# The last stage of a two-layer graph kernel: statistics instructions on VectorE, scale-and-offset normalising on ScalarE

**Profiler page.** The page is one execution under the profiler, slowest core; times in us unless marked ns, Lnnn a source line. Parts: engine busy times, 40 slices in busy tenths (PEclk is TensorE's granted clock), DMA queues, the critical chain, the costliest instruction groups (busy, mean ns, idle before and its releaser), DMA issues.

```text
span 1865.6 us, 57175 instructions
## 1 busy us (share of the span) xinstructions
PE 983.1 (53%) x16034; PEld 859.2 (46%) x16034; DVE 1397.6 (75%) x2830; ACT 910.5 (49%) x2752; POOL 1313.3 (70%) x1274
## 2 busy tenths in 40 slices
PE   0447786777777699377641545454444399200000
PEld 0335675666666588255541445454444388200000
DVE  2458999999989799899941545455554499599997
ACT  0387676766666433277763332323333233555552
POOL 0777777777775288555547777777777477788886
PEclk9878888888888899665675666666666699655555
DMA  2234555445554333265543444444444343233332
GB/s 58 43 70 113 127 123 128 121 115 121 121 120 107 94 99 99 84 204 202 199 148 78 100 108 102 106 103 105 110 100 114 78 107 101 69 106 102 107 107 83
DMA packets 278209, 204.37 MB, mean 110 GB/s; under 512 B 94470, under 2 KB 246461, under 8 KB 278142
## 3 DMA queue, kind: packets, MB, share of 16 engines
q1 hardware_dynamic: 235774, 165.84, 31.0%
q0 software_dynamic: 25088, 25.74, 8.0%
q10 hardware_dynamic: 17280, 11.99, 2.5%
HBM read 125.32 MB, written 77.73 MB: 109 GB/s over the span
## 4 chain that ended last, share of the span: by engine, by line
POOL 35%; issue 22%; DVE 21%; DMA 5%; ACT 5%; DVEq 4%; PE 3%; POOLq 2%; SPq 2%; ACTq 1%
POOL work L542 20%; POOL acc L294 9%; POOL work L501 3%; DMA work<-in_x 2%; DVE work L928 2%; DVE work L993 2%; DVEq L289 2%; DVE work L1001 2%; DVE acc L1045 2%; DVE onehot L872 2%; DVE work L1040 1%; DVE work L1003 1%; DVE work L929 1%; DVE work L939 1%; DVE acc L987 1%
## 5 line engine op out<-in xcount | busy, mean ns | idle before, releaser
L1096 PE MATMUL bank<-steprow,onehot 128*128 128x65 bf16 (+1 forms) x14208 | 589.0, 207 | 323.0 <-DVE onehot L872 267.5
L1096 PEld LDWEIGHTS bank<-steprow,onehot 128*128 128x128 bf16 x14208 | 557.2, 107 | 355.3 <-DVE acc L294 188.7
L501 POOL DMA_INDIRECT work<-in_x,idx_now x392 | 428.3, 1093 | 164.5 <-issue 113.2
L542 POOL DMA_INDIRECT work<-hs_dram,idx_now x392 | 381.1, 972 | 133.6 <-issue 119.2
L294 POOL TENSOR_TENSOR acc<-acc,work 128x260 f32 (+1 forms) x240 | 194.7, 811 | 111.0 <-ACT work L657 51.5
L719 ACT ACTIVATE work<-work,ewe 128x64 f32<-128x64 f32 x392 | 98.9, 335 | 309.0 <-DMA work<-hs_dram,idx_now 309.0
L900 DVE TENSOR_TENSOR work<-work 128x520 f32<-128x520 f32 x98 | 67.8, 691 | 235.7 <-ACT work L599 235.7
L893 DVE TENSOR_SCALAR onehot<-node_of,rel 128x512 bf16<-128x512 bf16 x480 | 233.5, 564 | 12.1 <-PE bank L1096 11.9
L872 DVE TENSOR_SCALAR onehot<-node_of,rel 128x512 bf16<-128x512 bf16 x704 | 233.6, 374 | 0.0
L294 DVE TENSOR_TENSOR acc<-acc,bank 128x260 f32 (+1 forms) x352 | 148.0, 420 | 62.9 <-issue 54.0
L657 ACT ACTIVATE work<-bank 128x260 f32<-128x260 f32 (+1 forms) x240 | 91.1, 386 | 163.8 <-PE bank L1096 113.5
(11 more groups left out here) (176 smaller groups left out, 1830.6 us busy)
## 6 DMA issues: line engine op xcount, KB each, us to landing
steprow<-rows_dram SPq DMA_DIRECT2D x472, 97.5 KB
rows_dram<-work SPq DMA_DIRECT2D x98, 390.0 KB, 3.7
x_dram<-work SPq DMA_DIRECT2D x49, 256.0 KB, 2.0
hs_dram<-work SPq DMA_DIRECT2D x49, 256.0 KB, 2.2
work<-x_dram SPq DMA_DIRECT2D x49, 256.0 KB, 2.7
work<-in_ef SPq DMA_DIRECT2D x97, 128.0 KB
work<-in_x SPq DMA_DIRECT2D x48, 256.0 KB, 2.8
out<-work SPq DMA_DIRECT2D x48, 256.0 KB, 2.2
```

What stands on the lines that cost most here:

```text
L501: nc.gpsimd.indirect_dma_start(g1[u][:, o:o + D], None, x[:, :], bass.IndirectOffsetOnAxis(ap=idx_now[u][:, n:n + 1], axis=0)).then_inc(s_ ...
L542: nc.gpsimd.indirect_dma_start(g3[u][:, n * D:(n + 1) * D], None, hs_d[:, :], bass.IndirectOffsetOnAxis(ap=idx_now[u][:, n:n + 1], axis=0) ...
L1096: last = T.matmul(u[:, q, 0:cols], onehot[:, n, t, q * P:(q + 1) * P], steprow[:, 4 * v + n, t, part, 0:cols], start=(t == 0 and part == 0 ...
```

**Old kernel.**

| what | value |
|---|---|
| time, median of 3 runs | 1866.08 us (1860.92 to 1866.58) |
| profiled execution: its own time | 1867.77 us |
| profiled execution: span | 1865.6 us |
| DVE (VectorE) busy, 1700 to 1740 us | 38.28 of 40 us |
| POOL (GpSimd) busy, 1700 to 1740 us | 32.74 of 40 us |
| ACT (ScalarE) busy, 1700 to 1740 us | 22.65 of 40 us |
| PE (TensorE) busy, 1700 to 1740 us | 0 |

**Reference program.**

```python
out = jax.ops.segment_sum(msg, dst, num_segments=N) + bias      # msg = h[src] * dinv[src] * ew * dinv[dst]
l1 = jnp.where(out > 0, out, prelu_w * out)                     # prelu_w is a scalar
z = x + l1                                                      # x: normalised output of the first layer
m = jnp.mean(z, axis=-1, keepdims=True)
v = jnp.var(z, axis=-1, keepdims=True)
result = (z - m) / jnp.sqrt(v + 1e-5)
```

**Modification.** The node factor is applied on VectorE, as one product with `dinv` broadcast over the features. ScalarE forms relu of the negated value, and the leaky relu is written as the value plus (1 - slope) times that, to which VectorE adds the first layer's row in the same instruction; GpSimd adds the result to the nodes. Mean and variance come from VectorE's `bn_stats` and `bn_aggr`, one instruction of each per node. ScalarE forms the inverse deviation as exp(-0.5 ln(v + eps)), VectorE the offset, and ScalarE normalises each node with an activation that takes a scale and a bias per partition. The function tables that ScalarE needs are preloaded ahead of the stage. GpSimd has two operations per batch in place of three.

```diff
@@ -207,6 +207,12 @@
         xdt = [cb.take(8 * D) for _ in range(2)]
         var, mean, rstd, rdin = [cb.take(NODES) for _ in range(4)]
         g3 = [cb.take(8 * D) for _ in range(4)]
+        stats = [cb.take(8 * 6).rearrange("p (n s) -> p n s", s=6) for _ in range(2)]
+        mv = [cb.take(8 * 2).rearrange("p (n s) -> p n s", s=2) for _ in range(2)]
+        inv = [cb.take(8) for _ in range(2)]
+        off = [cb.take(8) for _ in range(2)]
+        lnv = [cb.take(8) for _ in range(2)]
+        epst, omslo = cb.take(1), cb.take(1)
         rows3_w = [cb.take(8 * R) for _ in range(2)]
         parts3_w = [cb.take(8 * 3 * R // 2).bitcast(BF16) for _ in range(2)]
         rows3 = [t.rearrange("p (n r) -> p n r", r=R) for t in rows3_w]
@@ -223,8 +229,7 @@
         names = """passed pads nat_d nat_s nat_w flags_d misc_d consts_d weights_d dch src_ready ppe0 ppe1 ppe2 cst16 sources
         tables acc_init tr m_ready colmax max_ready z_ready relu_ready exp_ready sum_ready mex_ready den_ready rc_ln
         rc_ready q_ready w_ready captured fix_row fix_pe fix_q fix_a fix_store deg_max dinv_sqrt z1 z z_sum z_cen z_sq
-        z_sum2 z_var z_std z_rstd x1_t x1_tc hsp hs_out hs_acc x1m p3_clear o_sc o_b o_neg o_x o_z o_sum o_cen o_sq
-        o_sum2 o_var o_std o_rstd o_out""".split()
+        z_sum2 z_var z_std z_rstd x1_t x1_tc hsp hs_out hs_acc x1m p3_clear o_sc o_b o_neg o_y o_z o_st o_mv o_ln o_inv o_off o_out""".split()
         S = {n: sem("s_" + n) for n in names}
 
         ph = [{n: sem(f"s_{n}_{p}") for n in "rows_ready hi mid_in mid parts_ready built mm moved added".split()} for p in (1, 3)]
@@ -471,7 +476,7 @@
 
             def load_x1(b, u, i):
                 if not first(b, 4):
-                    sp.wait_ge(S["o_x"], b - 3)
+                    sp.wait_ge(S["o_y"], b - 3)
                 sp.dma_start(xin[u].rearrange("p (n f) -> p n f", f=D), own_view(x1_d, b)).then_inc(s_x1in[u], 16)
 
             def store_out(b, u, i):
@@ -482,7 +487,7 @@
                     sp.dma_start(short_window(out), tv[0:TAIL_N // Q, WB - 1, :]).then_inc(s_outst[u], 16)
                 else:
                     sp.dma_start(win_view(out, b), tv).then_inc(s_outst[u], 16)
-            staged(sp, (10, store_out, 4), (0, load_x1, 4))
+            staged(sp, (8, store_out, 4), (0, load_x1, 4))
             for u in range(4):
                 sp.wait_ge(s_outst[u], 16 * (uses(u, 4) + (1 if u == (CHUNKS - 1) % 4 else 0)))
 
@@ -550,16 +555,11 @@
                 nc.gpsimd.tensor_tensor(nodes(b), nodes(b), b1r[:, :].unsqueeze(1).broadcast_to([P, 8, D]), ALU.add).then_inc(S["o_b"], 1)
 
             def add_x1(b, u, i):
-                pool.wait_ge(S["o_neg"], b + 1)
-                pool.wait_ge(s_x1in[u], 16 * (i + 1))
-                nc.gpsimd.tensor_tensor(xds[u % 2], xds[u % 2], xin[u], ALU.add).then_inc(S["o_x"], 1)
-
-            def out_mul(b, u, i):
-                pool.wait_ge(S["o_rstd"], b + 1)
-                if not first(b, 4):
-                    pool.wait_ge(s_outst[u], 16 * i)
-                nc.gpsimd.tensor_tensor(x1s[u].rearrange("p (n f) -> p n f", f=D), nodes(b), by_node(rstd, b), ALU.mult).then_inc(S["o_out"], 1)
-            staged(pool, (1, add_bias, 2), (3, add_x1, 4), (8, out_mul, 4))
+                pool.wait_ge(S["o_y"], b + 1)
+                held(pool)
+                nc.gpsimd.tensor_tensor(nodes(b), nodes(b), xdt[u].rearrange("p (n f) -> p n f", f=D), ALU.add).then_inc(S["o_z"], 1)
+
+            staged(pool, (4, add_x1, 2), (1, add_bias, 2))
 
         @block.scalar
         def _(act):
@@ -725,16 +725,39 @@
             late_moves(ph[1])
 
 
+            nc.scalar.preload_act_table_set("natural_log_exp_and_others")
             act.wait_ge(ph[1]["added"], STEPS)
+            act.wait_ge(S["p3_clear"], 1)
             held(act)
 
-            def scale_sum(b, u, i):
-
+            def negative_part(b, u, i):
+
+                act.wait_ge(S["o_b"], b + 1)
+                if not first(b):
+                    act.wait_ge(S["o_y"], b - 1)
+                held(act)
+                nc.scalar.activation(xds[u].rearrange("p (n f) -> p n f", f=D), accn[:, bass.ds(8 * b, 8), 0:D], ACT.Relu, scale=-1.0).then_inc(S["o_neg"], 1)
+
+            def inverse_deviation(b, u, i):
+
+                act.wait_ge(S["o_mv"], b + 1)
+                if not first(b):
+                    act.wait_ge(S["o_off"], b - 1)
+                nc.scalar.activation(lnv[u], mv[u][:, :, 1], ACT.Ln, bias=epst).then_inc(S["o_ln"], 1)
+                act.wait_ge(S["o_ln"], b + 1)
+                nc.scalar.activation(inv[u], lnv[u], ACT.Exp, scale=-0.5).then_inc(S["o_inv"], 1)
+
+            def normalise(b, u, i):
+
+                act.wait_ge(S["o_off"], b + 1)
+                if not first(b, 4):
+                    act.wait_ge(s_outst[u], 16 * i)
+                held(act)
                 for n in range(BATCH):
-                    o = at(accn, BATCH * b + n)[:, :, 0:D]
-                    last = nc.scalar.activation(o, o, ACT.Copy, scale=at(dinv[:, :], BATCH * b + n))
-                last.then_inc(S["o_sc"], 1)
-            staged(act, (0, scale_sum, 2), (5, square("o_cen", "o_sum2", "o_sq"), 2), (6, deviation("o_var", "o_std"), 2))
+                    last = nc.scalar.activation(x1s[u][:, n * D:(n + 1) * D], at(accn, BATCH * b + n)[:, :, 0:D].rearrange("p n f -> p (n f)"),
+                                                ACT.Identity, scale=inv[u % 2][:, n:n + 1], bias=off[u % 2][:, n:n + 1])
+                last.then_inc(S["o_out"], 1)
+            staged(act, (6, inverse_deviation, 2), (2, negative_part, 2), (7, normalise, 4))
 
         @block.vector
         def _(dve):
@@ -1022,6 +1045,8 @@
             for t in rows3:
                 V.memset(t[:, :, D:], 0.0)
 
+            V.memset(epst, EPS)
+            V.tensor_scalar(omslo, slo[:, 0:1], -1.0, 1.0, ALU.mult, ALU.add)
             V.memset(rel[0:1, 0, STEPS - 1:], float(WIN)).then_inc(S["p3_clear"], 1)
             for u in range(2):
                 dve.wait_ge(s_hsst[u], 16 * uses(u))
@@ -1032,20 +1057,38 @@
 
             dve.wait_ge(ph[1]["added"], STEPS)
 
-            def negatives(b, u, i):
-
-                dve.wait_ge(S["o_b"], b + 1)
+            def scale_sum(b, u, i):
+
+                V.tensor_tensor(nodes(b), nodes(b), by_node(dinv, b), ALU.mult).then_inc(S["o_sc"], 1)
+
+            def with_x1(b, u, i):
+
+                dve.wait_ge(S["o_neg"], b + 1)
+                dve.wait_ge(s_x1in[u], 16 * (i + 1))
                 if not first(b):
                     dve.wait_ge(S["o_z"], b - 1)
-                V.tensor_scalar(xds[u].rearrange("p (n f) -> p n f", f=D), nodes(b), 0.0, slo[:, 0:1], ALU.min, ALU.mult).then_inc(S["o_neg"], 1)
-
-            def residual(b, u, i):
-
-                dve.wait_ge(S["o_x"], b + 1)
-                V.scalar_tensor_tensor(nodes(b), nodes(b), 0.0, xds[u].rearrange("p (n f) -> p n f", f=D), ALU.max, ALU.add).then_inc(S["o_z"], 1)
-
-            staged(dve, (6, variance("o_sq", "o_sum2", "o_var"), 2), (4, residual, 2), (4, centre("o_z", "o_sum", "o_cen"), 2),
-                   (2, negatives, 2), (7, inverse("o_std", "o_rstd"), 2))
+                V.scalar_tensor_tensor(xdt[u % 2], xds[u % 2], omslo, xin[u], ALU.mult, ALU.add).then_inc(S["o_y"], 1)
+
+            def statistics(b, u, i):
+
+                dve.wait_ge(S["o_z"], b + 1)
+                if not first(b):
+                    dve.wait_ge(S["o_out"], b - 1)
+                for n in range(BATCH):
+                    last = V.bn_stats(stats[u][:, n, :], at(accn, BATCH * b + n)[:, :, 0:D].rearrange("p n f -> p (n f)"))
+                last.then_inc(S["o_st"], 1)
+                dve.wait_ge(S["o_st"], b + 1)
+                held(dve)
+                for n in range(BATCH):
+                    last = V.bn_aggr(mv[u][:, n, :], stats[u][:, n, :])
+                last.then_inc(S["o_mv"], 1)
+
+            def offsets(b, u, i):
+
+                dve.wait_ge(S["o_inv"], b + 1)
+                V.scalar_tensor_tensor(off[u], mv[u][:, :, 0], -1.0, inv[u], ALU.mult, ALU.mult).then_inc(S["o_off"], 1)
+
+            staged(dve, (6, offsets, 2), (0, scale_sum, 2), (3, with_x1, 4), (5, statistics, 2))
 
         @block.tensor
         def _(pe):
```

**Outcome.** The kernel now needs 3.0% more time.

| | before | after |
|---|---|---|
| time, median | 1865.87 us | 1920.42 us |
| lowest to highest, 4 runs each | 1860.92 to 1866.58 | 1916.08 to 1922.33 |
| profiled execution: time, span | 1867.77, 1865.6 us | 1916.08, 1913.9 us |
| one turn of the last stage, in the hardware loop | 4.94 us (two L1003 rows) | 6.11 us (mean of the loop) |

The change makes the kernel slower by 54.5 us: ratio 1.0303, 95% interval [1.0286, 1.032].

A forecast was written before the change was run, and what follows sets the result against it. A serial loop through ScalarE (3.5 us) and VectorE's statistics (2.2 us) was to set a 5.7 us turn, 0.76 more than before; times 49 turns, 37 us: 1866 + 37 = 1903 us, 8 in 10 between 1872 and 1940.

The forecast's parts named there:

- the wait closes a serial round: Last stage: statistics of batch b wait for normalised output of b-2, so ScalarE's turn (3.5 us) and VectorE's statistics run serially.
- VectorE's scaling and leaky part hide beside ScalarE: Last stage, VectorE: scaling and the leaky part, about 0.7 us each, run beside ScalarE's work and add nothing.
- Eight normalising instructions at 2.1 us: ScalarE's part of the loop: eight normalising instructions per turn take 2.1 us, like the eight of L735 before.
- The statistics at 2.2 us: VectorE's part of the loop: eight statistics at about 0.15 us, eight aggregations at about 0.1, with the ends 2.2 us.
- Ln and Exp at 0.21 each: ScalarE's part of the loop: Ln and Exp take 0.21 us each per turn, with a wait between them.
- The negative part at 0.63: ScalarE's part of the loop: forming the negative part takes 0.63 us per turn.
- Three or four hops between the engines at 0.1: Loop of the last stage: three or four semaphore hops per turn, about 0.1 us each, an estimate.
- GpSimd does not bind: Last stage: GpSimd, rid of one of three operations, does not set the pace.
- The strongest way to the other side: VectorE's sixteen statistics instructions every 0.05 us end in 1.0 us: turn 4.5 us, about 1845 us; chance of faster 0.14.

**Why the prediction was right, and what it sized wrongly.**

The cause is one wait in the wrong place. In the changed kernel VectorE's statistics of batch b wait until ScalarE has normalised batch b-2, while ScalarE, ahead of that normalising in its order, waits for the statistics of the batch before. The two engines alternate, and a turn is the sum of 1.96 us on VectorE and about 4.15 us on ScalarE with the gaps between the engines: 6.11 us where it was 4.94. With that wait alone moved to the instruction that overwrites the offsets, every instruction unchanged, the kernel took 1822.97 us, 97.5 us less than the changed kernel's 1920.42 and 43 us less than the 1865.59 of the kernel before, measured beside it.

- **That the wait closes a serial round** (a chain of waits that runs through both engines and from each turn into the next) was forecast from the order of functions and the semaphores, and holds: in the trace VectorE waits 2.0 us for normalising and ScalarE 2.2 us for the aggregation in each turn. It outweighs that VectorE was left with less to do: it was busy for 22.51 of 40 us, where it had been for 38.28.
- **That VectorE's scaling and leaky part hide beside ScalarE** holds: they take 0.69 and 0.74 us, and after them VectorE still waits 1.96 us for normalising.
- **Eight normalising instructions at 2.1 us**, taken from eight that scale without a bias, was the term that was mis-sized: with a bias per partition beside the scale they take 2.75 us. With the bias taken out of them, and the wait left where it was, the eight took 2.00 us and the kernel 1881.43 us, 39 us less than the changed kernel. So these longer instructions are a large part of the 54.5 us lost, but only through the wait: with the wait moved, taking the bias out gave 3.9 us, within the spread of the runs.
- **The statistics at 2.2 us** were estimated too high: 1.17 for eight `bn_stats`, 0.15 of wait, 0.64 for eight `bn_aggr`, in all 1.96 us. The estimate went by 0.15 us from one short instruction to the next in the loop. That is the distance between three steps of VectorE's sequencer in the kernel before (L1040 at 1702.06, L1009 at 1702.21, L1001 at 1702.36), of which the earlier trace rows shows only the middle one. The `bn_stats` came every 0.14 us, the `bn_aggr` about every 0.07.
- **Ln and Exp at 0.21 each**: Exp took 0.21, Ln with a bias operand 0.30, and both with the wait between them 0.54. **The negative part at 0.63**: the first normalising instruction starts 0.53 us after it. **Three or four hops between the engines at 0.1**, for which no row was named: the three gaps in the turn, 0.04, 0.07 and 0.23 us, are 0.34 together.
- Put in place of the forecast terms, these make 5.7 + 0.65 - 0.24 + 0.12 - 0.10 = 6.13 us, with 6.11 measured, and the loss is 54.5 us in place of 37, inside the range of 1872 to 1940 us. The errors go both ways: that the turn was short by only 0.4 us is in part luck, because the statistics were taken 0.24 us too long.
- **GpSimd does not bind**: it was busy for 14.08 of 40 us and waited up to 3.9 us for VectorE in a turn.
- **The strongest way to the other side**, sixteen statistics instructions every 0.05 us and so a turn of 4.5 us, did not come about: they took 1.96 us with the wait between them. With 1.0 us in its place the measured turn would still be about 6.11 - 0.96 = 5.15 us (an estimate), longer than the 4.94 of before. The wait was the lever.

**What to carry to other kernels.**

When work is moved between engines, write down for each new wait in which turn it is fulfilled, and by which function in the other engine's order. Here ScalarE's turn began by waiting for the last thing that VectorE does in the turn before, and the last thing that VectorE does in a turn waited for the last that ScalarE does in the same one. Two such waits in opposite directions add up all that lies between them on both engines, however idle both look. A wait that guards a buffer against being overwritten belongs on the instruction that overwrites it, not on the start of the function. And make one thing cheaper only after asking what sets the turn: the same 0.75 us per turn on ScalarE was worth 39 us inside the serial round, and outside it 4 us, which is within the spread of the runs.

**What the runs showed of the hardware.**

**A bias per partition lengthens a short ScalarE instruction by more than a quarter.** An ACTIVATE on 64 elements with a scale per partition was recorded with 332 ns (median, without the bias) and 425 ns with a bias beside it; on eight instructions it is 2.00 against 2.75 us. The page "ScalarE: Activation LUTs" of the Trainium skill, section "What ACT_TABLE_LOAD costs", states about 93 ns for each operand of this kind; the trace agrees, with 93.

**Some VectorE instructions and GpSimd's additions do not run side by side.** In the first turns of the changed stage, where GpSimd's additions fall beside them, VectorE's products and leaky parts took more than twice their usual time (timeline of the kernel after):

```profile
1608.81 1.66 DVE L1062 TENSOR_TENSOR acc<-acc,dinv 128x512 f32<-128x512 f32 x1
1609.89 1.61 POOL L555 TENSOR_TENSOR acc<-acc,b1r 128x512 f32<-128x512 f32 x1
...
1610.40 1.66 DVE L1070 SCALAR_TENSOR_TENSOR work<-work 128x512 f32<-128x512 f32 x1
1611.98 0.68 DVE L1062 TENSOR_TENSOR acc<-acc,dinv 128x512 f32<-128x512 f32 x1
```

The L1062 at 1611.98, beside which GpSimd begins only at 1612.23, takes 0.68 us; the same instruction beside an addition 1.66. The statistics, with one input, took 1.10 us beside GpSimd's additions in the kernel with the wait moved, no longer than elsewhere. The page "SBUF — State Buffer" of the Trainium skill, section "Who interferes with whom", states that a VectorE instruction with two SBUF inputs contends with a GpSimd instruction that reads SBUF, and one with at most one SBUF input, outside the modes of VectorE that use both of its port pairs, does not; these rows agree. In the kernel before, the two engines met in every turn of the hardware loop. Centring (L995), a two-input instruction, started together with GpSimd's bias addition (L550), and one of the two waited; where it was the addition, the next VectorE instruction (L1040, with a single tensor as its input) was the longer one (timeline of the kernel before):

```profile
1741.70 1.17 POOL L550 TENSOR_TENSOR acc<-acc,b1r 128x512 f32 x1
1741.71 1.72 DVE L995 SCALAR_TENSOR_TENSOR acc<-work,acc  x1
...
1743.35 0.47 DVE L1040 TENSOR_SCALAR work<-acc,slo 128x512 f32 x1
...
1746.65 0.69 DVE L995 SCALAR_TENSOR_TENSOR acc<-work,acc  x1
1746.65 1.72 POOL L550 TENSOR_TENSOR acc<-acc,b1r 128x512 f32 x1
...
1747.26 1.40 DVE L1040 TENSOR_SCALAR work<-acc,slo 128x512 f32 x1
```

So about 1 us of VectorE's busy time in each turn of 4.94 was time held up (1.72 against 0.69, or 1.40 against 0.47), and a single input alone did not keep an instruction free of it. With the wait moved, GpSimd's two additions fall beside the statistics and the aggregation. That is a likely part of why that kernel is 43 us faster than the kernel before; no run took that part by itself.

**In the hardware loop, with addresses in registers, the serial round is longer.** In the first turns of the changed stage, written out with fixed addresses, a turn took 5.77 us, and 6.11 in the hardware loop, with the same instructions on the engines. One turn with fixed addresses:

```profile
1635.37 0.30 ACT L746 ACTIVATE work<-work 128x8 f32<-128x8 f32 x1 [2.03 <-DVE work L1083]
1635.70 0.21 ACT L748 ACTIVATE work<-work 128x8 f32<-128x8 f32 x1
1635.83 0.63 ACT L739 ACTIVATE work<-acc 128x512 f32<-128x512 f32 x1
...
1636.36 2.74 ACT L757 ACTIVATE work<-acc,work 128x64 f32<-128x64 f32 x8
...
1639.20 1.11 DVE L1078 BATCH_NORM_STATS2 work<-acc 128x6 f32<-128x64 f32 x8 [1.83 <-ACT work L757]
...
1640.46 0.64 DVE L1083 BATCH_NORM_AGGREGATE work<-work 128x2 f32<-128x6 f32 x8
1641.14 0.30 ACT L746 ACTIVATE work<-work 128x8 f32<-128x8 f32 x1 [2.04 <-DVE work L1083]
```

Beside the loop's turn from 1742.34 to 1748.46 us in the profile after, the difference lies in three steps: from the start of Exp (L748) to that of the negative part (L739) 0.13 us with fixed addresses and 0.28 in the loop, from the end of normalising (L757) to the first statistics 0.10 and 0.23, and from the first statistics to the aggregation 1.26 and 1.32. In the chain of waits of the kernel after, the engines' sequencers (ACTq, DVEq) stand at the first two of these places (start us, us, what):

```profile
1744.85 0.06 ACTq L739
...
1748.34 0.07 DVEq L1078
...
1748.46 0.09 DVE work L1078
```

That the register addresses, and not another part of the loop, make up these steps was not shown by a run.
